# Cross-attention and mixture of experts: padded token rows, a negated mean, batch seven's norm on GpSimd, and another order of dense units and tiles in the tail

## The edit

A row of `xrow`, `xs`, `zeros` and `sorted_x` has 264 numbers instead of 261; the three new ones are cleared once. VectorE negates the second mean in place after copying it to the row (one more small operation per batch), and the second norm adds it where it subtracted the mean. Batch seven's second norm is done by GpSimd, right after its `rstd2`, and no longer by VectorE. In the tail TensorE runs five dense units, six tiles, a unit, seven tiles, a unit, eight tiles and a unit; before it was six units, eleven tiles, a unit, ten tiles, a unit. VectorE takes the results in an order of its own, `RESULTS`: three units, a tile, a unit, a tile, a unit, and then TensorE's order.

```diff
-    ONE, STD, MEAN, GATE, TOKEN, ROW = DM, DM + 1, DM + 2, DM + 3, DM + 4, DM + 5
+    ONE, STD, MEAN, GATE, TOKEN, ROW = DM, DM + 1, DM + 2, DM + 3, DM + 4, DM + 8
...
-                ("lg", E, 0), ("lg", L, 0), ("warm", 3, 0), ("rank", E, 0), *dense(0, 6), *tiles(0, 11), *dense(6, 7),
-                *tiles(11, ST), *dense(7, U)]
+                ("lg", E, 0), ("lg", L, 0), ("warm", 3, 0), ("rank", E, 0), *dense(0, 5), *tiles(0, 6), *dense(5, 6),
+                *tiles(6, 13), *dense(6, 7), *tiles(13, ST), *dense(7, U)]
+
+        RESULTS = [*dense(0, 3), *tiles(0, 1), *dense(3, 4), *tiles(1, 2), *dense(4, 5), *tiles(2, 6), *dense(5, 6),
+                   *tiles(6, 13), *dense(6, 7), *tiles(13, ST), *dense(7, U)]
...
-            def norm2(k):
-
-                spread2(k)
+            def spread_rows(k):
+
                 pool.wait_ge(S["rstd2"], k + 1)
+                if k == L:
+                    pool.wait_ge(S["xn2"], T * L)
                 for i in range(T):
                     g.tensor_scalar(xrow[:, k, i, 0:DM], x_sb[:, k, i], mv2[:, k, i, 0:1], rstd2[:, k, i:i + 1],
-                                    ALU.subtract, ALU.mult).then_inc(S["xn2"], 1)
+                                    ALU.add, ALU.mult).then_inc(S["xn2"], 1)
+
+            def norm2(k):
+
+                spread2(k)
+                spread_rows(k)
                 deviation(k)
...
+            g.memset(xrow[:, :, :, TOKEN + 1:ROW], 0.0).then_inc(S["one"], 1)
             g.memset(xrow[:, :, :, ONE], 1.0).then_inc(S["one"], 1)
...
                 if kind == "wo":
                     spread2(n)
                     if n == L:
+                        spread_rows(L)
                         deviation(E)
...
                 for i in range(T):
                     v.tensor_scalar(xrow[:, b, i, 0:DM], x_sb[:, b, i], mv2[:, b, i, 0:1], rstd2[:, b, i:i + 1],
-                                    ALU.subtract, ALU.mult).then_inc(S["xn2"], 1)
+                                    ALU.add, ALU.mult).then_inc(S["xn2"], 1)
...
-                v.tensor_copy(xrow[:, b, :, MEAN], mv2[:, b, :, 0]).then_inc(S["var2"], 1)
+                v.tensor_copy(xrow[:, b, :, MEAN], mv2[:, b, :, 0])
+                v.tensor_scalar(mv2[:, b, :, 0], mv2[:, b, :, 0], -1.0, None, ALU.mult).then_inc(S["var2"], 1)
...
             norm2(E)
-            norm2(L)
             ranked(E - 1)
...
-            for kind, n, i in TAIL:
+            for kind, n, i in RESULTS:
                 if kind == "dense":
                     take_dense(n)
                 elif kind == "tile":
```

More of the change, by code:

```diff
@@ L369, in deviation @@
                 g.tensor_tensor(xrow[:, k, :, STD], mv2[:, k, :, 1], rstd2[:, k, :], ALU.mult).then_inc(S["std"], 1)
+            def spread_rows(k):
+                pool.wait_ge(S["rstd2"], k + 1)
+                if k == L:
+                    pool.wait_ge(S["xn2"], T * L)
+                for i in range(T):
+                    g.tensor_scalar(xrow[:, k, i, 0:DM], x_sb[:, k, i], mv2[:, k, i, 0:1], rstd2[:, k, i:i + 1],
+                                    ALU.add, ALU.mult).then_inc(S["xn2"], 1)
             def norm2(k):
                 spread2(k)
-                pool.wait_ge(S["rstd2"], k + 1)
-                for i in range(T):
-                    g.tensor_scalar(xrow[:, k, i, 0:DM], x_sb[:, k, i], mv2[:, k, i, 0:1], rstd2[:, k, i:i + 1],
-                                    ALU.subtract, ALU.mult).then_inc(S["xn2"], 1)
+                spread_rows(k)
                 deviation(k)
@@ L430, in scatter @@
                     pool.wait_ge(S["token"], 1)
-                    pool.wait_ge(S["one"], 1)
+                    pool.wait_ge(S["one"], 2)
                 if b == GROUPS[group_of[b]][0]:
@@ L1095, in job @@
                     if b == 0:
-                        pe.wait_ge(S["one"], 1)
+                        pe.wait_ge(S["one"], 2)
                     for c in range(C):
```

## What the kernel has to compute

```python
# x: (8, 256, 256); context: (8, 77, 192); 16 heads; 8 experts, one per token
x = x + attention(layernorm(x), context, Wq, bq, Wk, bk, Wv, bv, Wo, bo)
xt = layernorm(x).reshape(2048, 256)
logits = xt @ router_w + router_b
gate = max(softmax(logits)); idx = argmax(logits)
out_all = einsum('th,ehd->ted', xt, expert_w) + expert_b
y = gate[:, None] * out_all[token, idx]
out = x + y
```

## Where the time went without the edit

| What | us |
|---|---|
| median of 3 runs (lowest, highest) | 187.44 (186.78, 188.31) |
| time of the profiled execution | 187.64 |
| its span | 185.4 |
| TensorE busy | 171.8 (93%) |
| VectorE busy | 118.9 (64%) |
| ScalarE busy | 87.4 (47%) |
| GpSimd busy | 98.3 (53%) |
| GpSimd's 21 indirect stores of the tiles, busy | 20.7 |
| batch seven's logits begin on TensorE (with batch six's) | 137.18 |
| first dense unit begins on TensorE | 139.97 |
| fourth tile's product begins on TensorE | 155.88 |
| median from issue to landing of a tile's load | 2.3 |

### One profiled run, no edit

The page is one execution under the profiler, slowest core; times in us unless marked ns, Lnnn a source line. Parts: engine busy times, 40 slices in busy tenths (PEclk is TensorE's granted clock), DMA queues, the critical chain, the costliest instruction groups (busy, mean ns, idle before and its releaser), DMA issues.

```text
span 185.4 us, 4599 instructions
## 1 busy us (share of the span) xinstructions
PE 171.8 (93%) x1540; PEld 118.0 (64%) x1540; DVE 118.9 (64%) x419; ACT 87.4 (47%) x187; POOL 98.3 (53%) x136
## 2 busy tenths in 40 slices
PE   7899889899999999999998999999999988999980
PEld 2566665577677677668776666656764446677750
DVE  0394855366698798746766876822978885456541
ACT  2253356675655475475564464674120035535510
POOL 7456461500791598498396094183146004776782
PEclk9999999999999999999999999999999999999997
DMA  4899889999900001001001001001002145676310
GB/s 145 244 366 336 263 286 366 344 342 349 311 33 0 4 0 59 4 0 61 0 4 59 2 4 59 4 21 40 0 0 87 59 116 150 173 195 211 136 32 29
DMA packets 17048, 22.68 MB, mean 122 GB/s; under 512 B 3223, under 2 KB 10879, under 8 KB 17025
## 3 DMA queue, kind: packets, MB, share of 16 engines
q1 hardware_dynamic: 14496, 18.00, 31.1%
q0 software_dynamic: 1680, 3.71, 5.7%
q10 hardware_dynamic: 850, 0.68, 1.3%
HBM read 9.59 MB, written 13.71 MB: 126 GB/s over the span
## 4 chain that ended last, share of the span: by engine, by line
PE 68%; DVE 16%; issue 6%; POOL 4%; ACT 3%; POOLq 1%; DVEq 0%; ACTq 0%
PE bank L1050 8%; PE bank L1090 7%; PE bank L1020 7%; PE s_ps L1000 7%; PE bank L1141 5%; PE bank L981 4%; PE bank L1077 4%; PE s_ps L1149 3%; PE s_ps L1141 3%; DVE x_sb L852 3%; PE bank L1059 3%; PE bank L1118 3%; DVE smax L672 3%; POOL out_dram L451 2%; PE s_ps L1132 2%
## 5 line engine op out<-in xcount | busy, mean ns | idle before, releaser
L565 ACT ACTIVATE probs<-s_ps 77x512 f32<-77x512 f32 x64 | 32.7, 591 | 21.0 <-PE s_ps L1004 21.0
L672 DVE TENSOR_REDUCE smax<-bank 128x4 f32<-128x308 f32 x64 | 26.1, 470 | 15.4 <-PE bank L981 15.4
L451 POOL DMA_INDIRECT out_dram<-ys,xs x21 | 20.7, 986 | 17.8 <-DVE ys L831 13.4
L364 POOL TENSOR_TENSOR rstd<-mv,minus_half 128x2 f32<-128x2 f32 x8 | 5.8, 729 | 41.0 <-DVE xrow L713 41.0
L1000 PE MATMUL s_ps<-qT,kz 32*77 32x256 f32 x256 | 24.5, 389 | 0.6 <-ACT nmaxT L536 0.6
L435 POOL DMA_INDIRECT sorted_x<-xrow,row x14 | 14.4, 1025 | 6.3 <-DVE row L775 3.3
L1020 PE MATMUL bank<-probs,vaug 77*32 77x256 f32 x256 | 17.2, 385 | 0.0
L1050 PE MATMUL bank<-xnT,wq_sb 128*128 128x256 f32 x64 | 15.4, 384 | 1.2 <-DVE smax L672 0.8
L1141 PE MATMUL bank<-we_sb,xsT 128*128 x56 | 15.2, 394 | 1.3 <-DVE xsT L825 0.9
L1090 PE MATMUL bank<-wo_sb,attnT 128*128 128x256 f32 x64 | 15.8, 390 | 0.5 <-DVE smax L672 0.5
L1000 PEld LDWEIGHTS s_ps<-qT,kz 32*77 32x77 f32 x256 | 12.0, 141 | 5.8 <-issue 4.8
(11 more groups left out here) (149 smaller groups left out, 329.7 us busy)
## 6 DMA issues: line engine op xcount, KB each, us to landing
sorted_x<-zeros SPq DMA_DIRECT2D x11, 783.0 KB, 12.4
xs<-sorted_x SPq DMA_DIRECT2D x21, 130.5 KB, 2.3
x_sb<-in_x_dram SPq DMA_DIRECT2D x8, 256.0 KB, 7.7
we_sb<-in_L_ffn_expert_w_dram SPq DMA_DIRECT2D x15, 128.0 KB
we_less<-in_L_ffn_expert_w_dram SPq DMA_DIRECT2D x8, 128.0 KB
ctx_sb<-in_ctx_dram ACTq DMA_DIRECT2D x2, 231.0 KB
out_dram<-ys,xs POOLq DMA_INDIRECT x21, 2.9
wq_sb<-in_L_xattn_Wq_dram SPq DMA_DIRECT2D x1, 256.0 KB, 4.9
```

The source lines that it names most:

```text
L451: g.indirect_dma_start(out_rows[:, :], bass.IndirectOffsetOnAxis(ap=xs[n % RING][:, TOKEN:TOKEN + 1].bitcast(U32), axis=0), ys[n % RING][: ...
L565: a.activation(probs[:, n % U].rearrange("p r s -> p (r s)"), s_ps[r][0:SK, :], ACT.Exp).then_inc(S["exp"], 1)
L672: v.tensor_reduce(smax[:, i, 4 * r:4 * r + 4], bank_of["mx", b, k][:, 0:4 * SK].rearrange("p (h k) -> p h k", k=SK), AX_X, ALU.max).then_i ...
```

## Forecast, written ahead of the run

The forecast took TensorE to be busy throughout up to the tail and GpSimd's stores to set the kernel's end. It summed 187.4 - 0.3 (ahead of the tail) - 0.1 (tail) = 187.0 us, range 185.2 to 188.8.

## On the chip

New time over old: 1.0131, so slower.

The changed kernel took 189.94 us in the median of four runs (189.56 to 191.56), beside 187.73 us (186.78 to 188.31) for the kernel before: ratio 1.0131, 95% interval 1.0093 to 1.017. The forecast was 187.0 us with a range up to 188.8. The ratios go by fast runs alone, and the run of 190.76 us, 1.8% above the fastest of its ten, counts as slow.

The account below looks back on a forecast made before the run.

Parts of the forecast that it names:

- The norm on GpSimd costs the chain about 0.45 us: Tail, batch seven's norm: 1.18 us on GpSimd against 0.73 on VectorE; the extra negation adds about 0.05 us.
- Everything behind the norm starts 0.5 us later: Tail, chain to logits, rank, dense units and tile list: all of it starts 0.5 us later.
- The first tile's store starts near 152.6 us, 2 us earlier: Tail, three units taken first: first product ready near 152 us, its store near 152.6, 2 us earlier than before.
- The fourth tile waits for VectorE and begins near 155.6 us: Tail: VectorE adds two units, four sums of 0.54 us each, before the fourth tile's copy; that tile begins near 155.6 us.
- TensorE then has one more dense unit to run: Tail, after the fourth tile begins: one more dense unit, 1.7 us, so TensorE ends 0.5 to 1.6 us later.
- The unit's delay is nearly covered by slack: End of tail: TensorE's last store has about 1.3 us to spare; tail ends 0.8 us earlier to 0.4 us later.
- Shorter norms and nearly aligned rows gain 0.3 us ahead of the tail: Before the tail: GpSimd's second norm falls from 1.22 to 0.59 us a half, nobody waits for it; 0.3 us gain.
- The strongest way to slower: Norm stays 1.22 us a half, adding 1.27 us to the chain; full fourth-tile wait adds 1.1 us: 189.4 us.

## Afterwards

### Why the prediction was wrong

**The main cause.** The forecast was 187.0 us, up to 188.8, and the four runs measured 189.94 us. In every one of the four TensorE's mean clock was 0.991 or less; in the profiled one it fell to 0.62 and 0.53 of its full 2.4 GHz from 140 to 144 us, in the first dense units, which took 7.09 us for twelve matmuls where they had taken 5.40. With the new order of dense units and tiles the whole 1.69 us reached the end: the first and the last store came 1.71 and 1.72 us later than in a profiled execution of the same kernel with two more warming matmuls and a full clock. The changed kernel was timed 14 times in two comparisons. Seven runs had a clock of 0.991 or less and took 189.56 to 191.56 us (median 190.10, and 189.96 without the run of 190.76); seven had 0.998 or more and took 187.43 to 188.79 us (median 187.68), like the kernel before beside the latter (187.78). The four runs of the first comparison were all of the first kind, three of ten were in the second. The change is therefore not a steady 2.2 us slower: it is about even when the clock holds and about 2.4 us slower when it falls.

**What lets the clock fall.** With batch seven's second norm moved from VectorE to GpSimd, TensorE waits longer for the rows ahead of their transposes: its weight loads stand still for 0.93 us there instead of 0.51. TensorE's busy time from 134 to 140 us, just ahead of the dense units, goes with the clock behind it in all profiled executions:

| Kernel (one profiled execution of each) | busy, us of 6 | clock from 140 to 144 us |
|---|---|---|
| changed | 5.14 | 0.62, 0.53 |
| changed, second comparison | 5.12 | 0.55, 0.59 |
| changed, orders of before | 5.12 | 0.59, 0.55 |
| changed, norm back on VectorE | 5.44 | 1.00, 1.00 |
| changed, two more warming matmuls | 5.56 | 1.00, 1.00 |
| changed, orders of before and two more warming matmuls | 5.56 | 1.00, 1.00 |
| before | 5.59 | 1.00, 1.00 |
| before, new orders | 5.61 | 1.00, 1.00 |

That the wait is the cause and not a companion is shown by filling it. With two more warming matmuls, and the norm still on GpSimd, no run of 20 (two kernels, ten each) had a clock under 0.992; without them 14 of 24 had 0.991 or less (7 of 14 of the changed kernel, 7 of 10 with the orders of before). Within one comparison each, this was none of ten against 7 of ten, and none of ten against 3 of ten; in both pairs the order of dense units and tiles differed too, but either order had low runs with the wait open (7 of 14, 7 of 10) and none with it filled. With the norm back on VectorE one run of ten had 0.991 and took 189.63 us, and with only the orders changed two of nine had it (188.51 and 189.24 us), so a low run is not ruled out there. The wait is not the whole condition either: half of the changed kernel's runs kept their clock, and none of those is profiled.

The Trainium skill ("TensorE: Matmul & The Clock Gate", Part 1, "What's actually happening") says that the gate in front of the array sets its ratio by how busy TensorE has been recently, and that the count of slow matmuls at one kernel's start varies from run to run. This case agrees: TensorE did 0.45 us less work ahead of the dense units where the lower level followed, and seven of 14 runs of the same program had the low mean clock.

**What a fall costs.** The kernel before had a clock of 0.991 or less in 11 of 49 runs too: in 6 of the 30 timed beside the variants, and in 5 of 19 beside the changed kernel's ten, about as often as the 3 of those. But in the kernel before such runs took only 0.35 and 0.44 us longer than the others (by the medians of the 30 and the 19), and in the changed kernel 2.4 us. Where the fall lay in those runs is not known. The orders are a part of the difference: in the changed kernel with the orders of before, the profiled execution with the fall began its first store 1.78 us later than the one without it (two more warming matmuls), but its last only 0.25 us later, since GpSimd's wait behind the dense unit among the tiles shrank from 1.77 to 0.51 us. With the new orders nothing took the delay up. This rests on one profiled execution of each.

**Step by step.**
- *The norm on GpSimd costs the chain about 0.45 us, all with the negation 0.5.* Right in size: the two halves took 1.09 us (forecast 1.18) instead of 0.73 on VectorE, and the dense units began at 140.42 instead of 139.97 us. The 0.05 us for the negation look too low: TensorE waits 0.30 us for batch six's rows, which stay on VectorE, where it had waited 0.16, and it does so with batch seven's norm back on VectorE too. No run parts the negation from the longer rows.
- *Everything behind the norm starts 0.5 us later,* and nothing more follows. This is the step that failed. The forecast took each matmul at its old duration and asked only what a later start moves; a change of TensorE's clock stood in its sum at nothing. The wait changed the speed of what came behind it: 1.69 us, nearly four times the 0.45 us that had been counted.
- *The first tile's store starts near 152.6 us, 2 us earlier.* Right where the clock held: 152.57 us with only the orders changed, 152.46 with the two more warming matmuls. In the profiled execution with the low clock it was 154.17 us.
- *The fourth tile waits for VectorE and begins near 155.6 us, much as before.* The forecast put it 1 us too late: at full clock (two more warming matmuls) it began at 154.56 us, after a wait of 0.46 us. In the profiled execution with the low clock it was 156.05 us.
- *TensorE then has one more dense unit to run, 1.7 us, and ends 0.5 to 1.6 us later than at 180.29.* At full clock it ended at 180.87 us, 0.58 later; in the profiled execution with the low clock at 182.53, 2.24 later. A unit is a little longer than 1.7 us: three took 5.40 us, 1.80 each.
- *The unit's delay is nearly covered by slack, so the tail ends between 0.8 us earlier and 0.4 us later.* The last store came 0.31 us later at full clock (181.59 against 181.28 us), inside these bounds, and 2.03 us later (183.31) with the low clock. The sum took 0.1 us of gain for the tail, where the middle of the bounds is 0.2. At full clock the new order is no gain: alone it took 188.51 us beside 187.62 (ratio 1.0035, 1.0012 to 1.0057). The first store came 2.05 us earlier, but the last 0.66 us later, since GpSimd had nothing to store for 1.78 and 1.32 us behind the two units that now part the tiles, where the kernel before had one such gap of 1.05 us.
- *Shorter norms and nearly aligned rows gain 0.3 us ahead of the tail.* Not shown. The halves fell from 1.22 to 0.554 us, over twelve halves some 8 us of GpSimd. The tail's first warming matmuls began at 133.09 to 134.19 us in the six profiled executions with these rows and at 133.67 and 133.79 us in the two without, which decides nothing about 0.3 us. With the norm back on VectorE the changed kernel took 187.96 us (ratio 1.0011, 0.9983 to 1.0039), the new orders alone 188.51 (1.0012 to 1.0057): the intervals overlap, and what rows and negation are worth is open.
- *The strongest way to slower: a half stays at 1.22 us and TensorE waits the full time at the fourth tile, 189.4 us.* That this lies near the measured 189.94 us is chance. A half took 0.554 us, and the wait at the fourth tile was 0.70 us in the profiled execution.

**What stays open.** Why the low runs lose 2.4 us in the medians where the traces show 1.7 us. The two with a mean clock of 0.976 (190.76 and 191.56 us) probably had two falls. That is an estimate from the means: a low clock behind TensorE's last matmul costs no time but lowers the mean, and the profiled execution with one fall and such an end has 0.984, the one with a fall alone 0.991, so that a second fall would make about 0.975. Why the changed kernel met the low clock in four of four runs and then in three of ten: the two comparisons were made at different times, and no run here tells what else differed. So how often the change itself brings the fall is not settled. And whether the two more warming matmuls cost something: the changed kernel took 188.32 us with them (ratio 1.0033), but its own runs at full clock had a median of 187.68, in another comparison.

### What to carry to other kernels

When work is moved to another engine on a chain that TensorE waits for, price the longer wait twice: once as delay, and once as a risk for the clock of the matmuls behind it, above all where a dense stretch follows. Warming matmuls must be counted anew when the wait grows; two of them delayed nothing in the traces here, and no run of 20 with them was low, where 14 of 24 without them were. A unit of work between the tiles takes from the storing engine what an earlier first store has given it, and a wait of the storing engine can hide a delay that another order passes on to the end. And a handful of runs that agree can all be of one kind: read the clock of each run before the median, and see in a trace whether it fell where TensorE still had work.

### What was not expected of the hardware

TensorE did only 0.45 us less between 134 and 140 us than before the change (5.14 against 5.59 us), its longest wait among the weight loads there was 0.93 us, and all the same its granted clock was 0.62 and 0.53 in the four microseconds behind it. Seven of 14 runs of this program had the mean clock of such a run, 0.991 or less. And the second norm's half on GpSimd took 0.554 us instead of 1.223 us once it added a negated mean instead of subtracting and its rows were 1056 bytes instead of 1044; it then was a little shorter than the first norm's half with the same operations (0.590 us). Which of the two, operation or row length, made the difference was not separated.
